# The order of TensorE's work in a chain of 30 steps: block by block, or in pairs of blocks

### What is the reference?

```python
def step(h, _):                       # L0_ffn: 30 times
    h = h + 0.01 * jnp.tanh(h)
    h = h * jax.nn.sigmoid(h)
    h = _layernorm(h, ln_w, ln_b)
    h = jnp.einsum('bsc,dc->bsd', h, W) + b
    return (h, None)

x = x + _L0_gnn_ref(_layernorm(x), adj, ...)
x = x + _L0_ffn_ref(_layernorm(x), ln_w, ln_b, W, b)     # the chain
x = x + _L1_gnn_ref(_layernorm(x), adj, ...)
x = x + _L1_ffn_ref(_layernorm(x), ...)
```

### What was edited?

TensorE does the blocks of a set in pairs: bias products of two blocks, then the matmuls of both, then the transposes of two blocks. The wait for "gt" moves from ahead of a block's bias product to ahead of its matmuls. The number of instructions with work is the same, and the other engines' programs are untouched.

```diff
-            def z(L, r, j):
-                t_.wait_ge(fs["gt"], (L - SETS) * 4 + (j + 1))
-                if isinstance(L, int) and L > NS:
-                    t_.wait_ge(fs["out"], (L - NS - 1) * 4 + j + 1)
-                else:
-                    t_.wait_ge(fs["hp"], (L - 1) * 4 + (j + 1))
-                nc.tensor.matmul(ps[:, j, :], ones3[:], vrow[:], start=True, stop=False, skip_group_check=True)
-                for i in range(4):
-                    last = nc.tensor.matmul(ps[:, j, i * C:(i + 1) * C], GTr[:, 4 * r + j, i * P:(i + 1) * P], WT[:],
-                                            start=False, stop=(i == 3), skip_group_check=True)
-                last.then_inc(fs["z"], 1)
+            def zpair(L, r, j0):
+                pair = (j0, j0 + 1)
+                for j in pair:
+                    if isinstance(L, int) and L > NS:
+                        t_.wait_ge(fs["out"], (L - NS - 1) * 4 + j + 1)
+                    else:
+                        t_.wait_ge(fs["hp"], (L - 1) * 4 + (j + 1))
+                    nc.tensor.matmul(ps[:, j, :], ones3[:], vrow[:], start=True, stop=False, skip_group_check=True)
+                for j in pair:
+                    t_.wait_ge(fs["gt"], (L - SETS) * 4 + (j + 1))
+                    for i in range(4):
+                        last = nc.tensor.matmul(ps[:, j, i * C:(i + 1) * C], GTr[:, 4 * r + j, i * P:(i + 1) * P], WT[:],
+                                                start=False, stop=(i == 3), skip_group_check=True)
+                    last.then_inc(fs["z"], 1)
...
             def slot(L, r, lag2, now, ahead):
-                for j in range(4):
-                    if j < 1:
-                        if now:
-                            z(L, r, j + 3)
-                    elif ahead:
-                        z(L + 1, (r + 1) % SETS, j - 1)
-                    if lag2:
-                        tr(L - 2, (r - 2) % SETS, j)
+                if now:
+                    zpair(L, r, 2)
+                if lag2:
+                    tr(L - 2, (r - 2) % SETS, 0)
+                    tr(L - 2, (r - 2) % SETS, 1)
+                if ahead:
+                    zpair(L + 1, (r + 1) % SETS, 0)
+                if lag2:
+                    tr(L - 2, (r - 2) % SETS, 2)
+                    tr(L - 2, (r - 2) % SETS, 3)
```

### Where does the old version spend its time?

How to read it: one execution, slowest core, us unless ns; L and a number is a source line. 1 busy time by engine, 2 the same in 40 slices (tenths; PEclk the granted TensorE clock), 3 DMA queues, 4 the chain that set the end, 5 groups by cost and what they waited for, 6 DMA issues and landing times.

```text
span 1785.6 us, 39617 instructions
## 1 busy us (share of the span) xinstructions
PE 1546.6 (87%) x10393; PEld 1266.5 (71%) x10393; DVE 1359.7 (76%) x5442; ACT 1279.5 (72%) x2796; POOL 1313.9 (74%) x1164
## 2 busy tenths in 40 slices
PE   3665089999999999999999999666659789999998
PEld 2554067777777777777777777555646678989986
DVE  5999988888888888888888886799965333445539
ACT  2776289999999999999999996677314345556652
POOL 3775478888888888888888886577547777755564
PEclk9999589999999999999999999899759999999999
DMA  9200000000000000000000000000301222222274
GB/s 261 105 0 1 0 2 0 0 0 0 0 0 0 0 0 0 0 0 0 0 0 0 0 0 0 1 1 0 95 29 53 74 78 85 84 75 71 71 205 116
DMA packets 81988, 62.84 MB, mean 35 GB/s; under 512 B 12752, under 2 KB 71120, under 8 KB 81936
## 3 DMA queue, kind: packets, MB, share of 16 engines
q1 hardware_dynamic: 72848, 43.48, 8.7%
q0 software_dynamic: 9088, 18.76, 3.1%
HBM read 28.89 MB, written 33.32 MB: 35 GB/s over the span
## 4 chain that ended last, share of the span: by engine, by line
PE 62%; POOL 16%; issue 10%; DVE 8%; ACT 1%; DMA 1%; SPq 1%; POOLq 0%; DVEq 0%; ACTq 0%
PE ps L669 29%; PE ps L682 12%; PE ps L667 9%; POOL rows_in L1026 7%; PE ps L1187 4%; PE ps L1176 4%; POOL rows_out L1269 3%; POOL rstd L322 2%; POOL spare L339 2%; DVE X L1314 2%; DVE ps L508 1%; POOL nr L332 1%; POOL spare L331 1%; DVE fst L487 1%; PE ps L1036 1%
## 5 line engine op out<-in xcount | busy, mean ns | idle before, releaser
L669 PE MATMUL ps<-WT,GTr 128*128 128x128 f32 x3840 | 557.5, 288 | 0.0
L669 PEld LDWEIGHTS ps<-WT,GTr 128*128 128x128 f32 x3840 | 465.9, 191 | 109.1 <-issue 109.1
L524 DVE BATCH_NORM_STATS2 cst<-wide 128x6 f32<-128x128 f32 x1920 | 417.4, 280 | 99.0 <-ACT wide L593 98.6
L646 POOL TENSOR_TENSOR vr<-vvar,half 128x16 f32<-128x16 f32 x120 | 347.9, 2900 | 119.3 <-DVE vvar L554 119.3
L651 POOL TENSOR_TENSOR wide<-wide,vr 128x512 f32<-128x512 f32 x360 | 416.0, 1183 | 9.4
L682 PE MATMUL ps<-ident,wide 128*128 128x128 f32 x1920 | 290.8, 275 | 56.7 <-POOL wide L651 52.4
L598 ACT COPY GTr<-ps 128x512 f32<-128x512 f32 x480 | 280.2, 584 | 68.5 <-PE ps L682 66.9
L593 ACT ACTIVATE wide<-TH 128x512 f32<-128x512 f32 x480 | 305.1, 636 | 28.4 <-DVE TH L516 28.4
L516 DVE TENSOR_TENSOR TH<-ps,TH 128x512 f32<-128x512 f32 x480 | 325.4, 678 | 0.0
L587 ACT ACTIVATE TH<-ps 128x512 f32<-128x512 f32 x480 | 283.6, 591 | 10.5 <-DVE ps L508 10.5
L682 PEld LDWEIGHTS ps<-ident,wide 128*128 128x128 f32 x1920 | 228.5, 144 | 58.3 <-issue 54.0
(11 more groups left out here) (186 smaller groups left out, 2203.9 us busy)
## 6 DMA issues: line engine op xcount, KB each, us to landing
small<-rows_in SPq DMA_DIRECT2D x78, 130.0 KB, 2.2
rows_in<-empty SPq DMA_DIRECT2D x2, 4940.0 KB, 20.0
X<-in_x SPq DMA_DIRECT2D x8, 512.0 KB, 7.3
wide<-rows_out SPq DMA_DIRECT2D x16, 256.0 KB, 5.2
spare<-rows_out SPq DMA_DIRECT2D x16, 256.0 KB, 4.9
out<-X SPq DMA_DIRECT2D x16, 256.0 KB, 2.3
rows_out<-cap,ydst POOLq DMA_INDIRECT x156, 2.3
spare<-in_L_ffn_W1p SPq DMA_DIRECT2D x8, 256.0 KB, 5.7
```

The costliest lines, as they stand in the source:

```text
L524: nc.vector.bn_stats(cst[:, k, 4 * j + i, :], GG[:, q, j, i * C:(i + 1) * C]).then_inc(fs["bn"], 1)
L646: nc.gpsimd.tensor_tensor(vr[:, k, :], vvar[:, k, :], half[:, 0:16], ALU.pow).then_inc(fs["pow"], 1)
L669: last = nc.tensor.matmul(ps[:, j, i * C:(i + 1) * C], GTr[:, 4 * r + j, i * P:(i + 1) * P], WT[:], start=False, stop=(i == 3), skip_group ...
```

### How long did it take before?

| | before |
|---|---|
| time, median of 3 | 1789.11 us |
| the profiled execution | 1787.8 us, span 1785.6 us |
| TensorE matmul busy | 1546.6 us (87%) |
| VectorE busy | 1359.7 us (76%) |
| ScalarE busy | 1279.5 us (72%) |
| GpSimd busy | 1313.9 us (74%) |
| matmuls of the chain (669) | 557.5 us |
| transposes of the chain (682) | 290.8 us |
| bias products of the chain (667) | 185.2 us, 480 of them |

### What was predicted before the run?

The prediction took TensorE to bound the chain, with ScalarE just behind; 0.09 + 0.10 = 0.19 us per pair, 46 us over 480 blocks, gave 1743 us, and with some loss to waits it took 1746 us, range 1733 to 1776.

### Faster or slower?

Change in run time: -3.9%.

The changed kernel took 1719.32 us (median of four runs, 1717.1 to 1719.8) against 1789.09 us for the kernel before: ratio 0.9607, 95% interval 0.9591 to 0.9624.

A forecast was written before the change was run, and what follows sets the result against it.

The forecast's parts named there:

- That TensorE sets the pace: Steady chain: waits hold only TensorE, about 1.84 us for each of 480 blocks, 884 us, half of the kernel.
- That the small product's neighbours pay for a passage, and not the waits: TensorE around the bias product: entering and leaving it costs, 0.09 us beyond the transposes' pitch; transposes to matmuls show no gap.
- That the passage costs because the product is a small bfloat16 one: TensorE's bias product: the cost belongs to entering and leaving the small bfloat16 product, which pairs do half as often.
- The sum, 0.19 us per pair: TensorE's chain: 0.09 us from one passage less plus 0.10 from a cheaper second bias product, 46 us over 480 blocks.
- ScalarE's ceiling, 59 us: Steady chain: ScalarE's 27 us idle in 400 are 59 us over the chain, so it lies just behind the new pace.
- The way to the slower side: TensorE waiting for VectorE's additions or ScalarE's copies, some 0.25 us in each of 120 sets: 1819 us; chance of slower 0.09.

### Why the gain was larger than predicted

The main cause: TensorE bounds the chain, and each passage from 128-row instructions to the 3-row bias product and back cost it 0.30 us; with two bias products in a row there are 240 passages in place of 480, which saves 240 x 0.30 = 72 us, and 69.8 us were measured (1789.09 to 1719.32 us). With only the bias products paired, and matmuls and transposes in turn as before, the kernel took 1718.08 us, the whole gain; with only the matmuls and transposes paired it took 1789.96 us, none of it.

**That TensorE sets the pace: right.** Before and after, the chain of waits in the steady chain holds nothing but TensorE, and it is busy for 400 of 400 us at the full clock.

**That the small product's neighbours pay for a passage, and not the waits: right.** With the moved wait for ScalarE's copies put back ahead of the bias products the changed kernel took 1717.94 us, the same. With a bias product of 128 rows in the old order every wait of TensorE stood where it had stood before, and the gaps were gone. One reading behind this step was misnamed: the prediction found no gap "from transposes to matmuls", but there the bias product always lies between. The passage that has waits and no gap is that from matmuls to transposes, whose weight load starts at 702.59 us, 0.11 ahead of its transpose, without idle time.

**That the passage costs because the product is a small bfloat16 one: half right.** The prediction did not part rows from type. In the old order, with the bias product still bfloat16 but 128 rows high (125 of them zeros), the kernel took 1688.12 us and a block 1.54 us of TensorE for 1.84; in float32 with 3 rows the idle time ahead of the weight loads stayed. So the cause is the 3 rows beside 128. The traces show where the time goes: among instructions of 128 rows a weight load starts about 0.1 us ahead of its matmul, beside the one in progress (702.59 and 702.70 us); at either side of the 3-row product it starts no earlier than its own matmul (701.39 and 701.71 us, for both). The Trainium skill, page "TensorEngine Tiling (Array Packing)", section "Key Properties", says that changing the tiling mode drains TensorE. The idle times of 0.17 and 0.23 us ahead of these two weight loads at 3 rows, and none at 128, agree with it, but no run here shows which mode a 3-row product is given.

**The sum, 0.19 us per pair: the step that failed.** It counted two parts of a passage: 0.09 us between the transposes and the bias product, and 0.10 between the bias product and what follows (0.22 in place of 0.32). Both came out so: two bias products now take 0.53 us up to the matmuls where they took 0.64, and eight transposes 0.97 us up to the next bias product where they took 1.06. The matmuls behind were left out of the sum, as if they cost the same after any neighbour. But the weight load of the first of them does not start ahead, and the second matmul starts about 0.10 us late. This lies inside the row of the eight matmuls, where it can't be seen as a gap. With only the bias products paired both cases stand in one trace: eight matmul instructions take 0.99 us behind a bias product and 0.89 behind transposes. This third part, 0.10 us for each of 240 pairs, is 24 us; with it the sum is 70 us in place of 46, and 69.8 were measured. The sign was in the trace of the kernel before: the prediction quoted the 0.23 us of idle time ahead of that load but gave them no term, and among the chain's matmuls, 0.275 us long in the median, the longest takes 0.378; with 128 rows in the bias product the longest takes 0.276.

**ScalarE's ceiling, 59 us: wrong as well.** The prediction read from ScalarE's 27 us of idle time in 400 that the chain could gain about 59 us before ScalarE set the pace; its range went down to 1733 us, 56 us below the time before. The gain of 69.8 us went past it, and with a bias product of 128 rows 101 us were gained; only there ScalarE had no idle time. The busy time of its rows hid the rest, for a row can overlap the next one: with 128 rows its instructions are shown 0.94 us long and more, but start 0.46 to 0.53 us apart. In the kernel before, a tanh ahead of a wait counts as 0.59 us,

```profile
704.35 0.59 ACT L587 ACTIVATE TH<-ps 128x512 f32<-128x512 f32 x1
705.18 0.58 ACT L598 COPY GTr<-ps 128x512 f32<-128x512 f32 x1 [0.24 <-PE ps L682]
```

while the next instruction can start 0.48 us behind it: of the 0.83 us between the two, 0.35 were free, and 0.24 are shown as idle. The floor is the sum of the start-to-start distances. Per set these are 4 x (0.53 + 0.48 + 0.46), and 0.58 for the two scalings (700.29 to 700.87 us with 128 rows), together 6.46 us. The 1688.12 us answer to 7.37 - 101/120 = 6.53 us per set (7.37 is four blocks of 1.842); by its busy share ScalarE would have needed 6.88.

**The way to the slower side, TensorE waiting for two freed banks and two copies at once: did not come.** TensorE shows no idle time in the steady chain after the change.

### What carries over to other kernels?

In this kernel a matmul with 3 rows between matmuls of 128 rows cost more than its own time: 0.30 us per passage, in three places, ahead of it, behind it and inside the row of the matmuls that follow. Keep such products together or try filling them with zeros to 128 rows, which brought 31 us more here than the pairs, without a change of order. To see how much room the next engine has, add up the shortest start-to-start distances of its instructions rather than its busy time.

### What did the runs show of the hardware that was not expected?

- With 128 rows in place of 3 the bfloat16 bias product became cheaper between float32 products of 128 rows: 0.22 us to the next matmul in place of 0.32, while its weight load is shown at 0.10 us against 0.09.
- The idle time ahead of a weight load can be named after a wait that cost nothing: 0.42 us under ScalarE's copy in the changed kernel, 0.42 under "issue" with the wait put back, at the same total time.
- A 3-row product with 512 float32 columns takes 1.05 us up to the next matmul (one run), in bfloat16 0.32.
